# Sorting networks without comparisons inside runs that are already in order

### Which function is being tuned?

```python
idx_h = jnp.argsort(xh, axis=-2); xs = jnp.take_along_axis(xh, idx_h, axis=-2)
idx_w = jnp.argsort(xs, axis=-1); xs = jnp.take_along_axis(xs, idx_w, axis=-1)
...
vf = v.reshape(b, c, hw)                       # hw = 56 * 56 = 3136
idx = jnp.argsort(vf, axis=-1)
vs = jnp.take_along_axis(vf, idx, axis=-1)     # q1, k1, q2, k2 are gathered by idx as well
out1 = _reshape_attn(gat(q1), gat(k1), vs, temperature, True)
out2 = _reshape_attn(gat(q2), gat(k2), vs, temperature, False)
inv = jnp.argsort(idx, axis=-1)                # the orders are undone afterwards
out = _conv1x1(out1 * out2, w_proj)
...                                            # undo idx_w and idx_h
```

### What does the change do?

The generator leaves out a rest that is no longer than one sorted run (`rem > p`), and where the rest of a merge is one run of p and some elements of the next, it takes only as wide a part of each group as those elements can reach (`w`). The views learn pieces whose width is less than their distance.

```diff
@@ def network(n) @@
                 most = p // k - 1
                 if full:
                     pieces.append((0, full, 2 * p, k, most, 2 * k, k, k))
-                g = min(most, max(0, (rem - k) // (2 * k)))
-                if g:
-                    pieces.append((base, 1, 0, k, g, 2 * k, k, k))
-                if g < most and rem - 2 * k - 2 * k * g > 0:
-                    pieces.append((base, 1, 0, k + 2 * k * g, 1, 0, rem - 2 * k - 2 * k * g, k))
+                if rem > p:
+                    w = min(k, rem - p)
+                    g = -(-(rem - 2 * k) // (2 * k))
+                    if rem - 2 * k * g >= w:
+                        pieces.append((base, 1, 0, k, g, 2 * k, w, k))
+                    else:
+                        pieces.append((base, 1, 0, k, g - 1, 2 * k, k, k))
+                        pieces.append((base, 1, 0, k + 2 * k * (g - 1), 1, 0, rem - 2 * k * g, k))
@@ def pair_views(buf, piece, unit) @@
     if sb == 0:
-        r = buf[:, (base + j0) * u:(base + j0 + ng * sg) * u].rearrange(
-            "p (g two k) -> p g two k", two=2, k=w * u)
-        return r[:, :, 0, :], r[:, :, 1, :]
+        at = base + j0 + w - d
+        r = buf[:, at * u:(at + ng * sg) * u].rearrange("p (g two k) -> p g two k", two=2, k=d * u)
+        return r[:, :, 0, (d - w) * u:], r[:, :, 1, (d - w) * u:]
```

### What does the profiler show before the change?

One profiled execution on the slowest core, in us unless ns is written; L12 is line 12 of the kernel. 1 busy time (PEld: TensorE's weight loads), 2 busy tenths in 40 slices (PEclk: granted clock), 3 DMA queues, 4 the chain that ended last, 5 costly groups with the idle time before them and its releaser, 6 DMA issues. The chain is left out here.

```text
span 14884.8 us, 121541 instructions
## 1 busy us (share of the span) xinstructions
PE 6707.4 (45%) x42188; PEld 2746.4 (18%) x42188; DVE 13771.3 (93%) x8241; ACT 7130.0 (48%) x6595; POOL 6008.9 (40%) x4372
## 2 busy tenths in 40 slices
PE   4888825750137327426525724814733014433310
PEld 3444401210012112112111212201211002111100
DVE  4888778999999999999999999999999999989978
ACT  0000023455665665565565565565566555444543
POOL 0000000366666666666666666666666630000000
PEclk9999967885568658768757857856966557666655
DMA  2555532100001001001001000100100011221232
GB/s 46 139 144 144 150 78 67 45 27 13 11 12 45 17 12 42 20 12 39 24 12 35 27 12 31 32 12 25 37 12 11 34 33 50 89 66 55 77 76 66
DMA packets 342586, 699.23 MB, mean 47 GB/s; under 512 B 71006, under 2 KB 275007, under 8 KB 331127
## 3 DMA queue, kind: packets, MB, share of 16 engines
q1 hardware_dynamic: 337398, 675.91, 16.8%
q10 hardware_dynamic: 4544, 15.26, 0.4%
HBM read 480.98 MB, written 209.95 MB: 46 GB/s over the span
## 5 line engine op out<-in xcount | busy, mean ns | idle before, releaser
L1191 DVE COPY_PREDICATED arena<-psum,arena 128x4096 f32<-128x4096 uint32 (+26 forms) x1456 | 4010.8, 2772 | 49.1 <-ACT psum L1151 47.8
L1198 DVE COPY_PREDICATED arena<-psum,arena 128x4096 f32<-128x4096 uint32 (+26 forms) x1456 | 3971.8, 2744 | 42.0
L1017 PE MATMUL psum<-arena,wt 128*32 128x448 f32 x31360 | 3213.3, 571 | 1252.6 <-DMA arena<-xpad 699.4
L1116 POOL TENSOR_TENSOR arena<-arena 128x1024 int32<-128x1024 int32 (+26 forms) x1456 | 2079.8, 1435 | 3066.9 <-DVE arena L1183 3065.9
L1102 POOL TENSOR_TENSOR arena<-arena 128x1024 bf16<-128x1024 f32 (+26 forms) x1456 | 1977.4, 1364 | 3029.1 <-SPq L267 2827.4
L1139 ACT ACTIVATE arena<-arena 128x4096 f32<-128x4096 f32 (+26 forms) x1456 | 3071.6, 2126 | 70.1 <-DVE arena L1198 37.4
L1159 ACT ACTIVATE masks<-psum 128x512 fp8e4<-128x512 f32 (+27 forms) x1256 | 924.1, 736 | 3569.2 <-DVE arena L1198 3568.2
L1108 POOL TENSOR_TENSOR arena<-arena 128x1024 int32<-128x1024 int32 (+26 forms) x1456 | 2008.7, 1386 | 0.0
L1017 PEld LDWEIGHTS psum<-arena,wt 128*32 128x32 f32 x31360 | 1043.1, 115 | 3425.3 <-issue 2316.2
L1407 PE MATMUL psum<-ident,arena 128*112 128x128 f32 x896 | 197.1, 385 | 2444.7 <-ACT arena L1326 1882.2
L1183 DVE TENSOR_TENSOR arena<-arena 128x1024 f32<-128x1024 f32 (+26 forms) x1456 | 1166.1, 814 | 99.3 <-POOL arena L1108 99.2
(11 more groups left out here) (132 smaller groups left out, 7666.8 us busy)
## 6 DMA issues: line engine op xcount, KB each, us to landing
arena<-xpad SPq DMA_DIRECT2D x896, 108.5 KB, 2.4
arena<-simd SPq DMA_DIRECT2D x416, 210.0 KB, 4.2
arena<-simd SPq DMA_DIRECT2D x416, 196.0 KB, 4.3
xpad<-arena SPq DMA_DIRECT2D x8, 1924.0 KB, 8.2
arena<-in_x SPq DMA_DIRECT2D x8, 1568.0 KB, 7.8
x3d<-arena SPq DMA_DIRECT2D x8, 1568.0 KB, 5.2
prodd<-arena SPq DMA_DIRECT2D x8, 1568.0 KB, 5.2
arena<-prodd SPq DMA_DIRECT2D x8, 1568.0 KB, 13.5
```

What stands on the lines that cost most here:

```text
L1017: last = nc.tensor.matmul(psum[C * b:C * b + C, n % C_BANKS, 0:CROWS * W], wt[:, g, C * w:C * w + C], cx[i % 2][b][:, y0:y0 + CROWS, x0:x0 ...
L1116: last = nc.gpsimd.tensor_tensor(hi, packed_view(stmp, here, piece, 1), lo, ALU.subtract)
L1191: last = nc.vector.copy_predicated(lo, wide_mask(q, k, piece, here), hi)
L1198: last = nc.vector.copy_predicated(hi, wide_mask(q, k, piece, here), packed_view(ptmp, here, piece, NP))
```

### What were the times without the change?

| what | value |
| --- | --- |
| time, median of three runs | 14,898.59 us (14,898.33 to 14,907.5) |
| span of the profiled execution | 14,884.8 us |
| DVE busy | 13,771.3 us (93%), 8,241 instructions |
| ACT busy | 7,130.0 us (48%), 6,595 instructions |
| POOL busy | 6,008.9 us (40%), 4,372 instructions |
| PE busy | 6,707.4 us (45%), 42,188 instructions |
| DVE busy in 4,400 to 5,400 us (sort beside attention) | 972.5 us; ACT 594.1, POOL 636.6 |
| DVE busy in 9,400 to 10,400 us (the same, later) | 970.2 us; ACT 593.6, POOL 635.9 |
| DVE busy in 13,400 to 14,400 us (undoing) | 917.9 us; ACT 467.1, POOL 0 |

### What was predicted before the run?

VectorE was taken to bound the stages where the change acts. Savings in tails, level 1024 and images summed to 140 us, less 15 us for newly short second lots: 14,774 us predicted, between 14,730 and 14,820 us.

### What happened to the run time?

Change in run time: -0.71%.

The changed kernel takes 14,790.37 us (14,787.32 to 14,800.38, four runs) against 14,898.46 us (14,892.98 to 14,907.5, four runs): 108 us less, ratio 0.9929 with a 95% interval of 0.9918 to 0.9941.

What follows compares the result with a forecast made beforehand.

Steps and rivals of the forecast that it cites:

- Tails: Row network, last 64 elements, levels 64 to 512: 20 pieces at 0.4 us save 64 us in sorts, 12 us in undoing.
- Level 1024: Two steps' narrower copies save 34 us in eight sorts, minimums about 7 us; newly short second lots cost 15 us.
- Undoing, level 1024: The narrower copies of the two level 1024 steps save 8 us in two undoing rounds.
- Images: Image networks lose two small pieces each way, some 80 small instructions, saving about 15 us.
- The other side: Shorter second lots expose ScalarE's saves and mask work at every step: 176 us against 140 us saved; slower given 0.02.

### Why was the prediction right, and where it was off?

The prediction gave 14,774 us, 124 us less than before; 14,790 us came, 108 us less, inside its range. Its mechanism held; the sizes of its terms missed on both sides, and the misses partly cancel: the tails gave 84 us where it had 76 us, level 1024 gave 11 us where it had 34 us. That the total lies this near is in part luck.

**The main cause.** VectorE bounds the sorts, and work that left its stream left the time. With the 20 tails alone left out (the pieces of 16 to 31 comparisons on the last 64 elements at levels 64 to 512), the kernel took 14,810.6 us: that is 84 of the 108 us. In this kernel VectorE's minimums and copies in the sorts were busy 72.0 us less, the idle time ahead of them grew by 3.2 us, and the sorts took 70.6 us less. Of the rest, about 13.6 us are the image networks (the two image stages took 843.4 and 571.2 us on average in four kernels with the old network, 836.8 and 564.2 us in the two with the new one) and about 11 us the two narrowed steps of level 1024, measured alone, in an interval that holds no change.

**Tails.** They were priced at 0.4 us apiece from two lots of the timeline (a lot is the part of a step that is worked in one go; each step has two), 64 us in the sorts and 12 us in the undoing. Measured with the tails alone left out: 70.6 us, which is 0.44 us apiece, and 13.8 us. Reading start to start was the right way, but the one tail read has 16 pairs, where the 20 average 26. With every tail cut to one pair, the sorts gave 47.7 us for 3,968 pairs, 12.0 ns a pair, and the one pair that was left cost 0.14 us; by this a tail of 16 pairs costs about 0.32 us, an estimate. The 0.4 us, read at one place, was high for that tail and so, by luck, near the average. By durations a tail would have come out too dear: with every tail cut to one pair, the three instructions of one have records of 0.47 us together, while leaving them out gained 0.14 us. These instructions have records of 152 to 166 ns, but without the 480 of them VectorE was busy 30.0 us less, 62 ns for each; 6.9 us of that came back as idle time, and the sorts gained 22.9 us, 48 ns for each. The Trainium skill ("Perfetto Trace Analysis", section "Optimizing Scalar/DVE Operations") gives a data-access overhead of about 60 ns of engine time per VectorE instruction on SBUF and about 125 ns on PSUM, and says that the profiled latency is about twice that, because the write-acknowledgement half overlaps with the next instruction. The trace agrees that a record overstates the cost, here two and a half times, and its mean of 62 ns is near the SBUF figure. The PSUM figure doesn't show here: the two copies, which read their masks but not their data from PSUM, added 8.7 and 5.3 us of busy time in 160 each, 54 and 33 ns.

**Level 1024.** This is the step that failed in size. For the two steps whose second lots get narrower (distances 256 and 128), the prediction had 34 us of copies and 7 us of minimums saved in the sorts, 15 us given back as waiting, so 26 us net, and 8 us in the undoing. With only these two steps narrowed, the sorts lost 30.8 us of copies and 3.3 us of minimums, 34.1 us of busy time together; they gained 23.3 us of idle time ahead of the first of the two copies of a piece, and became 9.5 us shorter. The undoing became 1.2 us shorter. The two steps were not alike. The second lot cut from 320 to 128 pairs comes ahead of 3584-word copies, which then waited 18.0 us in place of 0.1 us; the one cut from 448 to 256 pairs comes ahead of 3840-word copies, which waited 2.9 us in place of 0.0 us. The price of the wait was taken from an existing idle sum without following the chain behind it. The timeline of the changed kernel shows that chain at the first of the two (start us, us, instruction; lines of DVE and ACT):

```profile
4733.20 3.73 DVE L1201 COPY_PREDICATED arena<-psum,arena 128x3072 f32<-128x3072 uint32 x1
...
4736.83 0.27 DVE L1186 TENSOR_TENSOR arena<-arena 128x128 f32<-128x128 f32 x1
4736.97 0.81 ACT L1162 ACTIVATE masks<-psum 128x768 fp8e4<-128x768 f32 x1 [6.05 <-DVE arena L1201]
4737.03 0.75 DVE L1194 COPY_PREDICATED arena<-psum,arena 128x512 f32<-128x512 uint32 x1
...
4737.67 3.19 ACT L1142 ACTIVATE arena<-arena 128x3584 f32<-128x3584 f32 x1
...
4737.82 0.77 DVE L1201 COPY_PREDICATED arena<-psum,arena 128x512 f32<-128x512 uint32 x1
...
4738.48 1.07 DVE L1186 TENSOR_TENSOR arena<-arena 128x896 f32<-128x896 f32 x1
...
4740.76 0.91 ACT L1154 ACTIVATE psum<-arena 128x896 f32<-128x896 bf16 x1
...
4741.77 4.36 DVE L1194 COPY_PREDICATED arena<-psum,arena 128x3584 f32<-128x3584 uint32 x1 [2.21 <-ACT psum L1154]
```

When the upper copy of the first lot ends (4736.93), ScalarE stores its masks (0.81 us), saves the next first lot's 3584 words (3.19 us) and writes its mask words (0.91 us), and only then can the next copy start, 4.84 us after that end. VectorE has the narrowed second lot and the next minimum to fill this, from 4736.83 to 4739.55, and then idles 2.21 us. The same place in the kernel before:

```profile
4751.64 0.56 DVE L1183 TENSOR_TENSOR arena<-arena 128x256 f32<-128x256 f32 x2
4751.79 0.81 ACT L1159 ACTIVATE masks<-psum 128x768 fp8e4<-128x768 f32 x1 [5.21 <-DVE arena L1198]
...
4752.10 1.72 DVE L1191 COPY_PREDICATED arena<-psum,arena 128x1024 f32<-128x1024 uint32 x2
...
4752.50 3.19 ACT L1139 ACTIVATE arena<-arena 128x3584 f32<-128x3584 f32 x1
...
4753.86 1.77 DVE L1198 COPY_PREDICATED arena<-psum,arena 128x1024 f32<-128x1024 uint32 x2
...
4755.47 1.27 DVE L1183 TENSOR_TENSOR arena<-arena 128x896 f32<-128x896 f32 x1
4755.59 0.91 ACT L1151 ACTIVATE psum<-arena 128x896 f32<-128x896 bf16 x1
...
4756.66 4.42 DVE L1191 COPY_PREDICATED arena<-psum,arena 128x3584 f32<-128x3584 uint32 x1
```

ScalarE's three instructions take the same 0.81, 3.19 and 0.91 us, and the old second lot with the next minimum filled 5.0 us, just enough. From the start of the second lot to that copy it is 5.02 us in the kernel before (4751.64 to 4756.66) and 4.94 us in the changed one (4736.83 to 4741.77): nearly all that was cut at this step stands there as idle time. That it is ScalarE's chain was shown by cutting the first lot's saves at the two steps of the changed kernel, which leaves out words that the second copy needs: the waits ahead of the 3584-word copies fell from 18.2 to 0.8 us, those ahead of the 3072-word copies from 22.4 to 7.6 us, and the time by 33.5 us. The 3072-word copies' part of it, about 15 us, was no new wait: they had waited nearly as long before the change.

**Undoing, level 1024.** Predicted 8 us, measured 1.2 us: the copies lost 6.9 us of busy time and the idle time ahead of them, which by the trace ended with ScalarE's saves, grew by 5.2 us. No run cuts the saves of this stage. The prediction carried no such term for this stage.

**Images.** Predicted 15 us, measured 13.6 us.

**The other side.** That shorter second lots would expose ScalarE at every step didn't come: with the tails alone left out, idle time ahead of the first copies went from 49.1 to 52.1 us. Where the tails stood, the second lot still holds 384 to 511 pairs, and the next first lot's minimum follows it before the copy that could wait. The lots of 480 and 496 pairs fill over 6 us with that minimum (5.4 us and 1.2 us), against the 4.8 us of ScalarE's chain for 3584 words above.

### What carries over to other kernels?

Work taken from the engine that bounds a stage is worth its full cost only while what remains still covers the other engines' chain at that place: add up that chain (here 4.8 us of mask store, save and mask words) and compare it with what is left to cover it, step by step. Price a small instruction by the next start, in a lot with it and a lot without it, not by its own duration. Where two parts of a change act at different steps, run each alone: here one part gave 84 us and the other, with 384 of the 900 pairs that left the sort of a tile, about 11 us.

### What did the runs show of the hardware?

A VectorE instruction that does almost nothing (one element, or four words a partition) has a record of 152 to 166 ns on average. Leaving out 480 of them lowered VectorE's busy time by 30.0 us, 62 ns for each, and shortened the sorts by 22.9 us, 48 ns for each.
